# One squaring activation in place of two, and another order of the key buffers, in a power-attention block on 8 cores

## What was changed

The two activations of a tile become one, over a three-dimensional view of both banks and both halves of the buffer. It waits for everything that either of the two waited for. The key and value buffers are used in the order 1, 0 in place of 0, 1, and the load of keys into buffer 1 waits for the end of the down projection (`s3_done`) instead of the end of the query projection (`s5_done`).

```diff
                     for jh in range(HK):
-                        slot = jh % 2
+                        slot = (jh + 1) % 2
+                        kb_early = slot == 1 and NT * 128 >= 4096
                         b.dma("sync", s_kb[slot], kb_sl(slot, 0, SCH * 128),
                               ksc_d[jh, :, 0:SCH * 128],
-                              waits=[kb_free[slot], (tm, s5_done),
+                              waits=[kb_free[slot],
+                                     (tm, s3_done) if kb_early else (tm, s5_done),
                                      (s_ke[0], s_ke[0].n), (s_ke[1], s_ke[1].n)])
...
-                                scol = sc_tok[:, j * 8 + jh:j * 8 + jh + 1]
-                                for hi in range(2):
-                                    src = pb[jp * 2 + hi][:, c0:512]
-                                    dst = a2[jp * 2 + hi][:, c0:512]
-                                    w = [(tm, qk_marks[j]), a2_free[jp * 2 + hi],
-                                         (vm, gate_vm[0])]
-                                    b.op("scalar", lambda e, src=src, dst=dst, scol=scol: e.activation(
-                                        dst, src, AF.Square, scale=scol),
-                                        mark=sm, waits=w)
+                                src = pball[:, jp * 1024:jp * 1024 + 1024].rearrange(
+                                    "p (h t) -> p h t", h=2)[:, :, c0:512]
+                                dst = a2p[jp].rearrange("p (h t) -> p h t", h=2)[:, :, c0:512]
+                                w = [(tm, qk_marks[j]), a2_free[jp * 2],
+                                     a2_free[jp * 2 + 1], (vm, gate_vm[0])]
+                                b.op("scalar", lambda e, src=src, dst=dst, j=j, jh=jh: e.activation(
+                                    dst, src, AF.Square,
+                                    scale=sc_tok[:, j * 8 + jh:j * 8 + jh + 1]),
+                                    mark=sm, waits=w)
```

## What the kernel has to compute

```python
def _L0_attn_ref(hidden_states, Wq, Wk, Wv, Wg, Wc, bc):   # H=8, R=2, D=128
    q = (hidden_states @ Wq).reshape(B, T, H * R, D)
    k = (hidden_states @ Wk).reshape(B, T, H, D)
    v = (hidden_states @ Wv).reshape(B, T, H, D)
    log_g = log_sigmoid(GATE_OFFSET + hidden_states @ Wg)
    # k, v and logG = cumsum(log_g) are repeated R times over the heads
    a = (einsum('bthd,bshd->bhts', q, k) / d ** 0.5) ** 2
    a = where(causal, a * exp(logG[t] - logG[s]), 0.0)
    y = einsum('bhts,bshd->bthd', a, v) / (sum(a, -1) + 1e-06)
    return y @ Wc + bc

xn = _layernorm(x)
s = _L0_attn_ref(xn, ...)
g = silu(ffn(xn))          # gate and up 2048 -> 5632, silu(g) * u, down 5632 -> 2048
x = x + s * g              # x is (8, 4096, 2048)
```

## The kernel as it stood

| What | Before |
|---|---|
| median of 2 executions | 8297.14 us (8180.69 and 8413.6) |
| profiled execution, its own time | 8180.69 us |
| its span on the slowest core | 8179.0 us |
| PE busy | 6814.3 us (83%) |
| ACT busy | 2304.4 us (28%) |
| squaring (L731), both forms and all widths | 1501.6 us in 2304 instructions |
| squaring (L731): idle before it, ended by PE L770 | 150.9 us, 340 times |
| chain that ended last: PE L714, ACT L731 | 7%, 7% |
| attention of the last block, about 7096 to 8020 us | ACT busy 39.03 us of the 50 from 7500 |
| granted TensorE clock, 7668 to 7682 us (start of a walk) | 0.52 |
| granted TensorE clock, 7684 to 7701 us (inside the same walk) | 1.00 |

### Its profile

How to read it: one execution, slowest core, us unless ns; L and a number is a source line. 1 busy time by engine, 2 the same in 40 slices (tenths; PEclk the granted TensorE clock), 3 DMA queues, 4 the chain that set the end, 5 groups by cost and what they waited for, 6 DMA issues and landing times.

```text
span 8179.0 us, 110240 instructions; the slowest of 8 cores (8142.3 to 8179.0 us)
## 1 busy us (share of the span) xinstructions
PE 6814.3 (83%) x43624; PEld 3412.7 (42%) x43624; DVE 994.4 (12%) x2180; ACT 2304.4 (28%) x3448; POOL 560.8 (7%) x1192
## 2 busy tenths in 40 slices
PE   7999987669999886668999897666799998866667
PEld 3444433334444344423444344443344433444443
DVE  1000012230000111121000011111300000100002
ACT  2221012222110115611220015664122101276761
POOL 0000001100000001100000000000000000000000
PEclk9999997789999998889999998888899999998989
DMA  4544342254444420053444431102444444300004
GB/s 94 76 76 71 67 79 38 57 137 75 75 77 68 86 54 22 12 146 81 78 77 70 75 73 35 24 17 63 129 76 75 76 68 84 61 22 22 12 12 124
DMA packets 240221, 544.37 MB, mean 67 GB/s; under 512 B 103841, under 2 KB 112161, under 8 KB 232033
## 3 DMA queue, kind: packets, MB, share of 16 engines
q0 software_dynamic: 93392, 377.58, 27.0%
q1 hardware_dynamic: 127890, 126.18, 5.2%
q10 hardware_dynamic: 18432, 33.56, 1.6%
HBM read 864.31 MB, written 50.33 MB: 112 GB/s over the span
## 4 chain that ended last, share of the span: by engine, by line
PE 69%; DMA 9%; ACT 9%; DVE 7%; issue 4%; POOL 1%; DVEq 0%; ACTq 0%; SPq 0%; POOLq 0%
PE pball L419 30%; PE pball L473 15%; ACT a2p L731 7%; PE pball L714 7%; PE pball L763 6%; PE pball L644 4%; PE pball L582 3%; PE pball L557 2%; DMA x<-x 2%; DVE a2p L810 2%; PE pball L874 2%; DMA out<-x 2%; DMA ar<-wk 2%; DMA ar<-wq 1%; POOL a2p L739 1%
## 5 line engine op out<-in xcount | busy, mean ns | idle before, releaser
L419 PE MATMUL pball<-ar 128*128 128x512 bf16 x11264 | 2442.2, 380 | 5.2 <-DVE ar L295 5.2
L731 ACT ACTIVATE a2p<-pball,sc_tok 128x512 bf16<-128x512 f32 (+3 forms) x2304 | 1501.6, 652 | 1322.4 <-PE pball L714 634.8
L419 PEld LDWEIGHTS pball<-ar 128*128 128x128 bf16 x11264 | 1104.2, 98 | 1341.7 <-issue 19.0
L473 PE MATMUL pball<-ar 128*128 128x512 bf16 x5632 | 1265.5, 386 | 88.6 <-DVE scrA L487 82.4
L714 PE MATMUL pball<-ar 128*128 128x512 bf16 x2304 | 776.6, 428 | 434.7 <-ACT a2p L731 428.7
L763 PE MATMUL pball<-ar,a2p 128*128 128x128 bf16 x8448 | 918.2, 225 | 228.6 <-POOL a2p L739 122.5
L763 PEld LDWEIGHTS pball<-ar,a2p 128*128 128x128 bf16 x8448 | 786.9, 104 | 431.8 <-issue 347.6
L473 PEld LDWEIGHTS pball<-ar 128*128 128x128 bf16 x5632 | 556.0, 99 | 797.4 <-issue 161.4
L770 PE MATMUL pball<-ones_col,a2p 128*128 128x1 bf16 x8448 | 852.0, 172 | 0.0
L770 PEld LDWEIGHTS pball<-ones_col,a2p 128*128 128x128 bf16 x8448 | 737.5, 98 | 121.2 <-issue 34.9
L430 ACT ACTIVATE a2p<-pball,gsc_s 128x512 bf16<-128x512 f32 x352 | 241.9, 687 | 1866.0 <-PE pball L419 1839.0
(11 more groups left out here) (92 smaller groups left out, 2137.8 us busy)
## 6 DMA issues: line engine op xcount, KB each, us to landing
ar<-gw POOLq DMA_DIRECT2D x176, 512.0 KB, 5.0
ar<-uw POOLq DMA_DIRECT2D x176, 512.0 KB, 7.2
ar<-dw POOLq DMA_DIRECT2D x176, 512.0 KB, 5.2
ar<-wq POOLq DMA_DIRECT2D x64, 512.0 KB, 5.0
x<-x ACTq DMA_DIRECT2D x128, 256.0 KB, 3.5
ar<-wc POOLq DMA_DIRECT2D x16, 2048.0 KB, 15.7
out<-x SPq DMA_DIRECT2D x128, 256.0 KB, 2.9
x_buf<-x SPq DMA_DIRECT2D x16, 1024.0 KB, 6.5
```

The costliest lines, as they stand in the source:

```text
L419: b.op("tensor", lambda e, half=half, cg=cg, ts=ts, bank=bank, slot=slot: e.matmul(pb[bank][:, 0:512], gu_sl(slot, half, cg), xnT_sl(cg, t ...
L473: b.op("tensor", lambda e, ic=ic, tc=tc, slot=slot: e.matmul(pb[tc][:, 0:512], hdn_sl(ic, tc * 128, 128), dn_sl(slot, ic % 4), start=(ic = ...
L731: b.op("scalar", lambda e, src=src, dst=dst, scol=scol: e.activation(dst, src, AF.Square, scale=scol), mark=sm, waits=w)
```

## Expected

ScalarE was taken to bound the attention inside walks, TensorE at their low-clock start. Savings of 33, 254 and 38 us sum to 325 us, from 8180 to about 7860 us, stated as 7870 us, range 7780 to 7980 us.

## On the chip

New time over old: 0.9668, so faster.

The changed kernel is faster by 3.3%: its time is 0.9668 of the time before, with a 95% interval of 0.9622 to 0.9713. In most executions of either kernel the cores of one die, or of both, were granted a lower clock and took longer, so the plain medians (8412.36 us over 14 runs with the change, 8387.2 us over 13 runs before) tell of that and not of the change, and the ratio and all times given from here on are those of the others. These took 7912.3, 7922.64 and 7924.83 us with the change, and 8177.34 and 8180.69 us before: their means are about 259 us apart, 3.2%, where about 310 us had been forecast.

A forecast was written before the change was run, and what follows sets the result against it.

The forecast's parts named there:

- Which engine bounds: Attention: ScalarE sets the pace inside a walk, 1.72 us a tile; TensorE at its start at clock 0.52, 1.92 us.
- The rival: Attention: merged squaring waits for both buffer halves, overlap goes, 620 tiles cost 1.92 us, 8304 us; slower by over 2%: 0.02.
- TensorE can nearly follow: Attention, inside a walk: TensorE's part after a squaring takes 1.35 us, beside the next tile's squaring, against a 1.31 us tile.
- The length of the merged squaring: Attention, ScalarE: one instruction over 1024 columns should take 1.11 us.
- The idle time ahead of it: Attention, ScalarE: gap stays 0.20 us, a tile costs 1.31 us; 620 tiles save 0.41 us each, 254 us.
- The first tiles of each walk: Attention: about 128 opening tiles save only 261 ns each, 33 us; some 210 at the low clock save nothing.
- The narrow tiles: Attention: the 192 narrower tiles save perhaps 0.2 us each, 38 us, as GpSimd's mask stays.
- The key load: Earlier load of keys: takes away under 1 us of waiting per block, since the gate transposes run beside it.
- The sum: Whole kernel: the attention terms add up to 325 us saved, from 8180 us to about 7860 us, then stated as 7870 us.

## Afterwards

### Why the prediction was right in direction and too large in size

**The forecast and the outcome.** Forecast were 7870 us, 310 us less than before, in a range of 7780 to 7980 us. At a mean granted clock of 0.92 to 0.93 on all cores the kernel took 8177 to 8181 us before and 7912 to 7925 us after, 259 us less: inside the range, and a sixth short of the gain.

**Main cause.** The kernel got faster because ScalarE set the step of the attention's inner loop and one instruction now does the work of two. A full tile at that pace went from 1.72 us (2 x 0.687 us, 0.20 and 0.15 us of idle time) to 1.37 us (1.114 and 0.26 us). The 672 full tiles from the sixth of each walk on got 236 us shorter together, 0.35 us each. With the squaring merged and nothing else changed the kernel took 7902 to 7913 us, as against 7912 to 7925 us with the whole change and 8177 to 8181 us before, and with the keys' part alone it took 8171 us. So the squaring makes the gain.

**Which engine bounds.** The prediction said that ScalarE sets the pace inside a walk, and TensorE in its opening at the low clock. Both hold: after the change too, TensorE was busy for 2.00 us of the 2 us from 7604, in an opening, at a granted clock of 0.50. The rival, that TensorE would stay at the low clock for the lack of overlap and the kernel take 8304 us, didn't come: the mean granted clock was 0.928, after 0.920. The prediction also said that TensorE can nearly follow a tile of 1.31 us, since its part after a squaring takes 1.35 us (its terms, 0.14, 0.59 and eight of 0.08 us, add up to 1.37) beside the next squaring. That holds: with two of the four waits left out, a tile took 1.30 us and TensorE's products had become the limit.

**The length of the merged squaring.** Forecast 1.11 us, measured 1.114 us.

**The idle time ahead of it: the step that failed.** The prediction carried the 0.20 us of idle time over and so counted 0.41 us saved for each of 620 tiles, 254 us. The merged squaring takes over the waits of both old ones, four in all, and each costs about 0.06 us in ScalarE's sequencer: the idle time became 0.26 us, and 0.35 us were saved a tile. That is 40 us less over 672 tiles. Because there were 52 more such tiles than forecast, which give back 21 us, the term came out at 236 us, 18 us too large. With two of the four waits left out, all else equal, the idle time fell to 0.15 us in every other tile and the median core went from 7900 us to 7858 us.

**The first tiles of each walk: a second step that failed.** The prediction gave 33 us to the first two tiles of each walk, 0.26 us each, and nothing to those behind them at the low clock. The first five together gave 15 us. TensorE bounds there, so most of what ScalarE saves is hidden, and merging even makes the third tile start 0.53 us later. By the sixth tile this is made up: its squaring starts 15.5 to 15.7 us after the end of the walk before without the change, and 15.2 to 15.7 us with it (medians of the lengths of walk). With the first five tiles squared in two again, the step from the second tile to the third went back from 2.97 us to 2.44 us and the attention took 14 us more, where five extra instructions in each of 64 walks at 0.26 us would be 83 us.

**The narrow tiles.** The prediction gave the three narrower tiles at the end of each walk 38 us. They gave 30 us: 293 us before and 263 us after, over 64 walks.

**The key load.** The prediction said under 1 us of waiting a block. The wait at the start of the last block's attention fell from 1.4 us to 0.9 us, the other three blocks had not waited for the load, and the keys' part alone took 8171 us, 0.1% under the time before.

**The sum, and what it left out.** The terms gave 325 us. Take away 18 us for the tiles at ScalarE's pace, 18 us for the openings and 8 us for the narrow tiles, and 281 us are left; the attention stages got 282 us shorter. The four output projections got about 16 us longer together (669 to 685 us, mean of cores 0 to 3) and all else about 5 us, which makes 261 us on these cores. Nothing in the prediction foresaw this. It had gone from 325 to 310 us without naming a reason, and that this is about the size of the 16 us was luck. With the squaring merged and the key buffers as before, the output projections took 677 us, with two waits fewer 698 us, with the first five tiles split 676 us, and with the keys' part alone, at a granted clock of 0.87, 670 us. TensorE waits there for VectorE (67.1 us before, 70.0 us after on core 3) and for loads of weights (61.2 and 64.3 us). Why these stages are longer wasn't tried and stays open.

### What to carry to other kernels

Where an engine sets the step of a loop, the cost of an instruction is its fixed part, its columns and the waits that are issued ahead of it. Merging two instructions saves one fixed part and one gap, but the merged one inherits all the waits of both: of several waits on one semaphore put the latest first, so that those it implies can be left out. A merged instruction also waits for the later of the two halves, which costs nothing while its own engine is the limit and delays the start where the producer is the limit. And after such a gain look for the next limit before you count on another: here it stood 0.07 us a tile away.

### What the runs showed of the hardware

- A wait issued by ScalarE's sequencer ahead of a squaring costs about 0.055 us: two, three and four waits gave 0.15, 0.20 and 0.26 us of idle time. The profile put the longest down to TensorE, which had not caused it: with two waits left out and the same products the idle time was 0.15 us.
  The Trainium skill, "Advanced Engine Details and Errata", section "Network/Comms", puts the reading of a semaphore's value from the sequencer at 50 to 100 ns. The 0.055 us a wait lies at the lower end of that; no run here shows whether a wait is such a read.
- A squaring over both PSUM banks costs no more per column than one within a bank: 1114 ns for 1024 columns and 687 ns for 512, 0.834 ns a column, against 0.83 ns between 128 and 512.
